# Mask and row maxima of four attention heads: one addition and one reduction in place of four fused operations

### What does this kernel compute?

```python
# layer 2 (layer 1 in the code): 32 query heads of 8 channels, on 8 key heads
scores = jnp.einsum('bkgld,bksd->bkgls', q, k) * scale
scores = scores + encoder_attention_mask[:, :, None, :, :]
attn = jax.nn.softmax(scores, axis=-1)
out = jnp.einsum('bkgls,bksd->bkgld', attn, v)
...
# layer 4 (layer 3 in the code): 16 heads of 16 channels
scores = jnp.einsum('bhtd,bhsd->bhts', Q, K) * scale
scores = jnp.where(mask, scores, jnp.float32(-jnp.inf))
attn = jax.nn.softmax(scores, axis=-1)
out = jnp.einsum('bhts,bhsd->bhtd', attn, V)
```

### What was edited?

In the `mask` step of layers 2 and 4 the four fused operations (add the mask, negate, and keep the minimum as an accumulator that a second instruction reads out) become two operations: one `tensor_tensor` that adds the mask to all four heads, and one `tensor_reduce` that takes the maximum of each head's 128 keys. The scores and the maxima are now kept with their own sign, so ScalarE's exponential has no scale of -1. The reduction waits for the addition by VectorE's semaphore, and the step counts as two parts. The first attention (layer 0 in the code) keeps its fused operations.

```diff
--- before.py
+++ after.py
@@ -147,7 +147,7 @@
 
 
 def parts(engine, step):
-    return 2 if step[0] in PARTS.get(engine, ()) else 1
+    return 2 if step[0] in PARTS.get(engine, ()) or step[0] == "mask" and step[1] in SUMMED_ON_PE else 1
 
 
 COUNT = {}
@@ -834,7 +834,7 @@
                 act.wait_ge(*end("less" if layer in SUMMED_ON_PE else "mask", *job))
                 exp_place_free(job)
                 if layer in SUMMED_ON_PE:
-                    finish(act.activation(E[:, slot(RING_E, job), :], S[:, slot(RING_S, job), :], ACT.Exp, scale=-1.0))
+                    finish(act.activation(E[:, slot(RING_E, job), :], S[:, slot(RING_S, job), :], ACT.Exp))
                     return
                 w = KEYS[layer]
                 s, e, m = (t[:, slot(r, job), :] for t, r in ((S, RING_S), (E, RING_E), (nmax, RING_S)))
@@ -1007,6 +1007,13 @@
                 masked_place_free(job)
                 w = KEYS[layer]
                 s, m, ps = S[:, slot(RING_S, job), :], nmax[:, slot(RING_S, job), :], whole("scores", *job)
+                if layer in SUMMED_ON_PE:
+                    s = s.rearrange("p (h s) -> p h s", h=4)
+                    dve.tensor_tensor(s, ps.rearrange("p (h s) -> p h s", h=4), bias.unsqueeze(1).to_broadcast([P, 4, P]),
+                                      ALU.add).then_inc(done["DVE"], 1)
+                    dve.wait_ge(*part("DVE", ("mask", *job), 1))
+                    finish(dve.tensor_reduce(m, s, AX.X, ALU.max))
+                    return
                 for h in range(HEADS_OF_JOB[layer]):
                     ins = dve.tensor_tensor_reduce(s[:, h * w:(h + 1) * w], ps[:, h * w:(h + 1) * w], bias,
                                                    -1.0, HUGE, ALU.add, ALU.min, m[:, h:h + 1])
```

### What did one profiled run look like?

How to read it: one execution, slowest core, us unless ns; L and a number is a source line. 1 busy time by engine, 2 the same in 40 slices (tenths; PEclk the granted TensorE clock), 3 DMA queues, 4 the chain that set the end, 5 groups by cost and what they waited for, 6 DMA issues and landing times.

```text
span 159.0 us, 3970 instructions; the slowest of 8 cores (156.0 to 159.0 us)
## 1 busy us (share of the span) xinstructions
PE 141.6 (89%) x1368; PEld 112.1 (70%) x1368; DVE 122.2 (77%) x456; ACT 76.8 (48%) x207; POOL 57.3 (36%) x87
## 2 busy tenths in 40 slices
PE   8669999999999999999956989998858799989972
PEld 3428787699886888678944769897536678877751
DVE  4137798898223977999867689999999887689982
ACT  3006987999304596876721534240205234356810
POOL 6003105022021459545144128798543122263100
PEclk9999999999999999999999999999999999999999
DMA  3789989994000000000000000000000000000001
GB/s 105 62 220 279 361 292 339 336 359 153 4 0 0 2 0 2 4 0 6 6 0 0 4 0 0 0 4 0 0 4 2 0 0 0 0 4 0 2 4 66
DMA packets 5635, 10.42 MB, mean 66 GB/s; under 512 B 1424, under 2 KB 4080, under 8 KB 4976
## 3 DMA queue, kind: packets, MB, share of 16 engines
q1 hardware_dynamic: 5616, 10.18, 21.8%
HBM read 9.91 MB, written 0.26 MB: 64 GB/s over the span
## 4 chain that ended last, share of the span: by engine, by line
PE 63%; DVE 20%; issue 5%; POOL 3%; DMA 3%; ACT 2%; SPq 1%; DVEq 0%; POOLq 0%; ACTq 0%
PE ring L469 12%; PE ring L511 11%; PE own L476 7%; PE ring L500 7%; PE own L544 4%; PE ring L581 4%; DVE early L1211 3%; PE ring L692 3%; DMA w_l<-in_wl 3%; DVE S L1011 3%; PE ring L589 2%; PE ring L715 2%; PE own L462 2%; PE own L525 2%; PE own L528 1%
## 5 line engine op out<-in xcount | busy, mean ns | idle before, releaser
L1011 DVE CUSTOM_DVE_ANT_0 S<-ring,mb 128x128 f32<-128x128 f32 (+1 forms) x128 | 32.5, 320 | 8.4 <-PE ring L500 5.2
L511 PE MATMUL ring<-const_t,E 128*128 128x128 f32 x160 | 21.9, 279 | 0.0
L961 POOL TENSOR_TENSOR S<-S,nmax 128x512 f32<-128x512 f32 x15 | 15.8, 1070 | 16.6 <-DVE nmax L1011 16.6
L511 PEld LDWEIGHTS ring<-const_t,E 128*128 128x128 f32 x160 | 18.4, 142 | 2.4 <-issue 0.8
L842 ACT ACTIVATE E<-S,nmax 128x256 f32<-128x256 f32 x32 | 15.9, 504 | 5.2 <-DVE nmax L1011 5.1
L859 ACT ACTIVATE ET<-ring 128x512 f32<-128x512 f32 x25 | 13.6, 595 | 5.1 <-PE ring L511 5.1
L837 ACT ACTIVATE E<-S 128x512 f32<-128x512 f32 x24 | 14.1, 628 | 2.7 <-DVE S L961 1.5
L1365 POOL TENSOR_TENSOR rs<-veps,minus_half 128x1 f32<-128x1 f32 x10 | 5.7, 565 | 23.7 <-DVE veps L1152 13.0
L1211 DVE TENSOR_TENSOR_SCAN early<-wP,early 128x516 f32<-128x516 f32 x8 | 12.1, 1535 | 0.3
L1033 DVE COPY ET<-ring 128x512 f32<-128x512 f32 x15 | 10.1, 686 | 2.8 <-PE ring L511 2.7
L968 POOL TENSOR_TENSOR early<-early,x1T 128x512 f32<-128x512 f32 x6 | 9.5, 1596 | 3.7 <-DVE early L1211 3.7
(11 more groups left out here) (202 smaller groups left out, 302.7 us busy)
## 6 DMA issues: line engine op xcount, KB each, us to landing
w_l<-in_wl SPq DMA_DIRECT2D x5, 1024.0 KB, 12.3
hT_in<-in_hin SPq DMA_DIRECT2D x2, 256.0 KB, 4.7
w_l<-in_wl SPq DMA_DIRECT2D x4, 128.0 KB, 6.4
w_l<-in_wl SPq DMA_DIRECT2D x2, 256.0 KB, 6.9
w_l<-in_wl SPq DMA_DIRECT2D x1, 512.0 KB, 11.9
rowt<-in_rows SPq DMA_DIRECT2D x3, 128.0 KB, 7.9
rowt<-in_rows SPq DMA_DIRECT2D x1, 384.0 KB, 12.2
X_in<-in_x SPq DMA_DIRECT2D x2, 128.0 KB, 8.2
```

The lines of the kernel that those rows point to most:

```text
L511: ins = pe.transpose(bank("turn", layer, b, n)[:, k, :], e[:, k * P:(k + 1) * P], ident)
L961: engine.tensor_tensor(s, s, m, ALU.subtract).then_inc(done[ENGINE_OF["less", layer, b, n]], 1)
L1011: ins = dve.tensor_tensor_reduce(s[:, h * w:(h + 1) * w], ps[:, h * w:(h + 1) * w], bias, -1.0, HUGE, ALU.add, ALU.min, m[:, h:h + 1])
```

### What were the times without the change?

| what | value |
|---|---|
| time, median of 3 runs | 161.75 us (161.37 to 162.24) |
| profiled execution, its own time | 160.77 us |
| its span, slowest core (core 2) | 159.0 us (cores: 156.0 to 159.0 us) |
| TensorE matmul busy | 141.6 us, 89% of the span |
| VectorE busy | 122.2 us, 77% |
| ScalarE busy | 76.8 us, 48% |
| GpSimd busy | 57.3 us, 36% |
| the chain that ended last | TensorE 63%, VectorE 20%, issue 5%, GpSimd 3%, DMA 3%, ScalarE 2% |
| granted TensorE clock, means of the cores | 0.977 to 1.000 |

### What was expected?

The prediction took VectorE to set the pace in layer 2, with little idle time in layer 4. Its terms 7.0 + 2.6 - 0.5 gave +9.1 us, some more if the reduction is paid by elements: 171.3 us, range 168.0 to 175.5 us.

### Did it help?

Change in run time: +5.9%.

| what | before | after |
|---|---|---|
| time, median | 161.75 us (161.37 to 162.24) | 172.7 us (171.58 to 175.62) |
| ratio after to before, 95% interval | | 1.0592 (1.0535 to 1.0649), +9.6 us |
| VectorE busy, instructions | 122.2 us, 456 | 132.6 us, 312 |
| TensorE matmul busy | 141.6 us, 89% | 144.4 us, 84% |
| the chain that ended last | TensorE 63%, VectorE 20% | TensorE 49%, VectorE 30% |

Three of the six executions after, the profiled one of 173.37 us among them, were disturbed and are left out of the ratio but not of the plain median, so the ratio is the one to use. The profiled spans after are 166.0 to 171.6 us.

A forecast was written before the change was run, and what follows sets the result against it.

The forecast's parts named there:

- The price of the old step: VectorE's mask step: four fused operations and accumulator reads, starts 0.21 us apart, cost 0.85 us a job, not 1.48 us.
- The price of the new step: VectorE's mask step: addition 0.665 us plus reduction 0.70 us less 0.08 us overlap, 1.29 us, 0.44 us more a job.
- The other reading, by elements: VectorE's new reduction of 512 elements to 4: nearer 0.95 us if its surplus goes by elements instead of outputs.
- Which engine set layer 2 before: Layer 2: VectorE sets the pace, without a gap from 64.6 us; 16 x 0.44 = 7.0 us, nearly all on the path.
- Layer 4: Layer 4's eight jobs: 3.5 us more, of which about 0.9 us goes into VectorE's idle time, leaving 2.6 us.
- The stretch between: Latency-bound stretch between layers 2 and 4: second sequence's work catching up may return about 0.5 us.
- The strongest rival: Layer 2: TensorE's full order alone releases the end, the sixteen masks hide in VectorE's waits, 162 us; chance of same 0.02.

### Why was the prediction right: the reduction's time on VectorE, in series?

The main cause is shown: on VectorE a job (the masks and row maxima of four heads; layer 2 has 16 of them on a core, layer 4 has 8) takes 1.32 us, in place of 0.85 us, because the new reduction starts 0.72 us after its addition and holds the next instruction back for another 0.60 us, while the fused operations followed each other every 0.21 us. With the reduction left out, and the addition kept, the kernel was 1.0% faster than before; with the reduction kept but freed of its wait it was 4.5% slower; with both it is 5.9% slower.

- **The price of the old step: right.** The prediction took it from the starts of successive instructions (0.21 us for a head) and not from the durations of the operation and of its accumulator read (0.29 + 0.08 us). By durations the change would have looked like a gain: 1.48 us for the old step against 0.665 + 0.70 us for the new one.
- **The price of the new step: 0.03 us too low.** It was put at 1.29 us and is 1.32 us. The addition (0.683 us) was put at 0.665 us, and the pause of 0.04 us after it was left out. The reduction was put at 0.70 us from one of 256 elements to 32, with its surplus counted by outputs; it is 0.686 us. The other reading, by elements (0.95 us), is refuted. The Trainium skill, "VectorE: DVE Perf Modes", section "Rules for kernel authors", says that `tensor_reduce` runs at 1x, the base rate, and is the slowest VectorE operation. This trace does not bear out the second part: the reduction took 0.686 us, as long as a plain copy of 512 elements out of PSUM (0.684 us), and a reciprocal of 256 elements took 1.753 us.
- **Which engine set layer 2 before: only half right.** The prediction held that VectorE set the pace there, because it had no gap from 64.6 us on, through what it counted as sixteen masks and four subtractions. Those 12 us hold only the last eight masks and three subtractions; the first eight have waits among and behind them of 1.03, 1.04 and 0.35 us. TensorE set the pace: it was busy 24.53 of 24.86 us, and with the reduction left out, so that VectorE had 3.07 us less work, the stretch stayed at 24.90 us. The direction survived because VectorE was close behind. The larger step added 1.32 - 0.845 = 0.475 us for each job, 7.6 us for sixteen, and lengthened the stretch by 6.4 us. The first 1.2 us went into VectorE's slack: 1.3 us of its waits vanished, the 1.03 us for an exponential wholly, while two subtractions that run beside GpSimd's took 0.5 us longer (2.88 in place of 2.36 us) and two others 0.2 us less. From there on every us counted. The prediction had 7.0 us with nothing absorbed; that this is near 6.4 us is in part luck.
- **The clock: not foreseen.** TensorE's second group of scores waits for a PSUM bank, which the kernel counts free only when the maxima are found. That wait grew from 0.20 to 2.06 us, and on five of eight cores the granted clock of TensorE then fell to the lower level (0.50 to 0.54). VectorE had to wait for the slowed matmuls (1.27 to 1.32 us on these five), and the stretch was 32.7 in place of 31.3 us, 1.4 us more. With layer 2 changed alone four cores of eight had the same loss; in how many executions it comes is not shown, as each kernel has one trace. The Trainium skill, "TensorE: Matmul & The Clock Gate", Part 1, says that a monitor of how busy the array is halves its clock after idle time. The trace agrees in part: the fall stands right behind the gap, and with a gap of 1.55 us (the reduction without its wait) no core had the longer stretch, but three cores had the gap of 2.1 us and kept the full clock.
- **Layer 4: mis-sized.** Of the 3.5 us that it charged for eight jobs (3.8 us at the measured price) the prediction let 0.9 us vanish in VectorE's idle time and kept 2.6 us. It was 3.6 us, in the whole change and with layer 4 changed alone. Of the idle time there, one wait is for the other sequence's scores. TensorE makes these behind transposes that now wait 0.77 us for a maximum, so this wait did not shrink but grew, from 0.35 to 0.78 us; another, of 0.37 us before a copy, did vanish.
- **The stretch between: size about right, reason not.** It gave back 0.3 us, where 0.5 us was forecast from work of the second sequence catching up. The 0.3 us are one pause of VectorE right behind the first sequence's residual sum. With the reduction left out, where nothing had been delayed, the stretch gave back as much (0.4 us), so it is not catching up; with layer 4 changed alone it gave back nothing. Why the pause goes with the fused operations of layer 2 stays open.
- **The sum.** Forecast 7.0 + 2.6 - 0.5 = +9.1 us, or 171.3 us after rounding up for the reduction. Measured by stretches on a core without the clock's drop 6.4 + 3.6 - 0.3 = +9.7 us, and by the ratio +9.6 us. The terms were 0.6 us too high and 1.0 us too low in the two layers, so the total is closer than its parts.
- **The strongest rival** was that TensorE's order hides the sixteen masks and the time stays at 162 us. It had the right engine and the wrong size: TensorE's order could hide 1.2 us of 7.6 us. The prediction set it aside for the missing idle time, which was read from the second half of the masks alone.

### What carries over to other kernels?

Price a row of short instructions by the distance between their starts, not by the sum of their durations: a fused operation with an accumulator read looks like 0.37 us and costs 0.21 us. A separate reduction reads all of its elements again, so replacing a fused reduction by a wider operation and a reduction pays only where the instructions saved cost more than that second pass. Idle time next to a full engine can be filled once at most: find out which engine's work fills the stretch, count how far the other is behind it, and charge in full all that goes beyond; idle time that waits for the product of the same work is no slack at all. When a step becomes two instructions, ask at which of them each of its buffers is counted free: here the banks of the scores are held until the reduction, which does not read them.

### What did the runs show of the hardware?

- On VectorE an instruction that does not wait for the one before starts 0.60 us after a 0.68 us one; one that waits on its semaphore starts 0.72 us after it, 0.04 us behind its end. The wait with its dependence is worth 0.12 us each time, 2.9 us over 24 jobs; with it taken out the stretches of the two layers became 2.0 + 1.0 us shorter. The Trainium skill, "VectorE: DVE Perf Modes", section "The DRAIN you can't avoid", says that a semaphore after each copy costs nothing extra in a chain; here both forms raise a semaphore, and it is waiting on it that costs 0.12 us, so for this pair the measurement decides.
- A gap of 2.05 to 2.09 us on TensorE, on all eight cores, was followed by the lower clock on five cores and not on three, in one execution of one program. The cores of such a kernel then differ by 1.4 us, and the metric is set by the slowest.
- A subtraction of 128x512 elements from SBUF to SBUF took 0.68 us on VectorE in most places, and 1.43 us where GpSimd ran operations of the same kind beside it (53.8 to 56.7 us on core 0 after); GpSimd's own took up to 1.49 us in place of 1.04 us. That the two slow each other down is argued from the overlap; no run separates them.
